# Low parts of x on GpSimd: other steps, and halves behind counting passes, in a fused attention and mixture-of-experts kernel

## What was changed

GpSimd's low parts of x for batches 0 and 1, and ScalarE's high parts with them, stand at steps 236 and 243 of the loop instead of 230 and 234. The low parts of batches 2 and 3 are made in two halves of 128x512 elements, each behind a wait for a fixed step of VectorE's counting: `cand` of rounds 3 and 4 for batch 2, of rounds 10 and 11 for batch 3. The second two splits of q and k (batches 2 and 3) and the second two mask sums (batches 1 to 3) have later step numbers.

```diff
--- before.py
+++ after.py
@@ -295,7 +295,8 @@
         slots += [("dn", B - 1, 0), ("dn", B - 1, 2)]
         ROUNDS = 15
         SHARED_WEIGHTS = [UNITS - 34, UNITS - 30]
-        SHARED_X = [UNITS - 26, UNITS - 22]
+        SHARED_X = [UNITS - 20, UNITS - 13]
+        LOW_ROUNDS = {2: (3, 4), 3: (10, 11)}
         EARLY = 2
 
         def passes_of(q):
@@ -724,8 +725,14 @@
 
                 pool.wait_ge(s_sxhi, b + 1)
                 wait_job(pool, "lg", b, 0)
-                x = xn2T[:, :, S * b:S * b + S]
-                pool.tensor_tensor(sx_lo[:, :, S * b:S * b + S], x, sx_hi[b % 2][:, :, :].bitcast(F32), ALU.subtract).then_inc(s_sxlo, 1)
+                if b < 2:
+                    x = xn2T[:, :, S * b:S * b + S]
+                    pool.tensor_tensor(sx_lo[:, :, S * b:S * b + S], x, sx_hi[b % 2][:, :, :].bitcast(F32), ALU.subtract).then_inc(s_sxlo, 1)
+                else:
+                    for c in range(DC):
+                        pool.wait_ge(s_top, 3 * LOW_ROUNDS[b][c] + 2)
+                        i = pool.tensor_tensor(sx_lo[:, c, S * b:S * b + S], xn2T[:, c, S * b:S * b + S], sx_hi[b % 2][:, c, :].bitcast(F32), ALU.subtract)
+                    i.then_inc(s_sxlo, 1)
 
             lowered = [0]
 
@@ -756,7 +763,7 @@
                 if s in SHARED_X:
                     shared_x_low(SHARED_X.index(s))
                 b, r = s // BATCH_STEPS + 1, s % BATCH_STEPS
-                split_at = (12, 15, 38, 42) if b > 1 else (23, 27, 38, 42)
+                split_at = (12, 15, 42, 46) if b > 1 else (23, 27, 38, 42)
                 if s == BATCH_STEPS * (B - 1) + 8:
                     for c in range(0, C, P):
                         link(pool.iota(earlier[:, :].bitcast(I32), [[1, P]], base=c + 1, channel_multiplier=0))
@@ -779,8 +786,8 @@
                 if 0 < b < B:
                     if r in split_at:
                         split(b, split_at.index(r))
-                    if r in (24, 28, 46, 50):
-                        build_am(b, (24, 28, 46, 50).index(r))
+                    if r in (24, 28, 48, 52):
+                        build_am(b, (24, 28, 48, 52).index(r))
                     if r == 32:
                         add_bias(b)
```

## The program it belongs to

```python
x = x + _L0_xattn_ref(_layernorm(x), ctx, ctx, adj, mask, Wq, bq, Wk, bk, Wv, bv, Wo, bo)
x = x + _L0_ffn_ref(_layernorm(x), gate_w, Wg, Wu, Wd, Sg, Su, Sd)

# in _L0_ffn_ref
scores = softmax(flat_x @ gate_w.T).T
topk_weight, topk_idx = top_k(scores, C)            # C = 256 of 2048 tokens, 16 experts
...
sg = hidden_states @ Sg.T
su = hidden_states @ Su.T
shared = gelu(sg) * su @ Sd.T
```

## The kernel as it stood

| | |
|---|---|
| median of 3 runs | 737.28 us |
| the profiled execution's own time | 737.82 us |
| its span | 735.9 us |
| PE busy | 702.8 us, 95% of the span |
| DVE busy | 604.8 us, 82% |
| ACT busy | 491.7 us, 67% |
| POOL busy | 242.9 us, 33% |
| mean granted TensorE clock | 0.993 |
| TensorE busy from 320 to 326 us | 6.00 us |
| wait of the score matmul at 311.93 us, for VectorE | 1.53 us |
| `xn` of L1047 at 307.94 us | 0.41 us |
| `cand` of L1214 at 383.38 us, and at 366.87 us | 0.16 us, 0.47 us |
| one counting pass of L1216, from start to the next start | 0.40 us |
| second low part in the loop (L728), from 308.75 us | 2.37 us |
| low parts in the rounds (L728), from 364.92 and 385.63 us | 2.40 us, 2.39 us |
| one high part of x on ScalarE (L870) | 1.05 us |
| end of TensorE's last shared matmul ahead of its 1.91 us wait | 387.5 us |

### Its profile

How to read it: one execution, slowest core, us unless ns; L and a number is a source line. 1 busy time by engine, 2 the same in 40 slices (tenths; PEclk the granted TensorE clock), 3 DMA queues, 4 the chain that set the end, 5 groups by cost and what they waited for, 6 DMA issues and landing times.

```text
span 735.9 us, 14861 instructions
## 1 busy us (share of the span) xinstructions
PE 702.8 (95%) x5240; PEld 564.3 (77%) x5240; DVE 604.8 (82%) x1432; ACT 491.7 (67%) x828; POOL 242.9 (33%) x235
## 2 busy tenths in 40 slices
PE   7789999999999999899998999999999999999994
PEld 4455665656666666466676789999999999999994
DVE  4888998899789898996688968888888888888752
ACT  3688898878887899894420126666666666666641
POOL 7419607270354601401100211333333333333322
PEclk9999999999999999999999999999999999999998
DMA  7684555241461324000600157677766776777522
GB/s 259 194 218 118 151 161 133 74 131 51 141 153 50 88 45 129 11 20 1 201 29 1 60 169 231 195 210 205 205 202 200 200 200 200 200 203 205 163 44 29
DMA packets 78380, 100.80 MB, mean 137 GB/s; under 512 B 5744, under 2 KB 55280, under 8 KB 78320
## 3 DMA queue, kind: packets, MB, share of 16 engines
q1 hardware_dynamic: 72176, 91.65, 41.5%
q0 software_dynamic: 6144, 8.39, 6.5%
HBM read 82.20 MB, written 17.83 MB: 136 GB/s over the span
## 4 chain that ended last, share of the span: by engine, by line
PE 77%; DVE 10%; ACT 4%; issue 4%; POOL 1%; DMA 1%; SPq 1%; DVEq 0%; POOLq 0%; ACTq 0%
PE ps_t L1362 9%; PE ps_t L1452 8%; PE ps_t L1453 7%; PE ps_t L1454 7%; PE ps_u L1373 6%; PE ps_s L1345 5%; PE ps_s L1568 4%; PE ps_s L1569 4%; PE ps_s L1570 4%; PE ps_m L1362 3%; PE ps_u L1452 2%; PE ps_u L1454 2%; PE ps_u L1453 2%; DVE sp L1004 2%; ACT sp L827 2%
## 5 line engine op out<-in xcount | busy, mean ns | idle before, releaser
L827 ACT ACTIVATE sp<-sp,mn 128x512 f32<-128x512 f32 x256 | 181.5, 722 | 40.6 <-DVE mn L1004 39.8
L1004 DVE CUSTOM_DVE_ANT_0 sp<-ps_s,am 128x512 f32<-128x512 f32 x256 | 172.0, 684 | 26.4 <-PE ps_s L1345 25.6
L1362 PEld LDWEIGHTS ps_t<-ident,sp 128*128 128x128 f32 x776 | 91.9, 141 | 54.3 <-issue 20.7
L1362 PE MATMUL ps_t<-ident,sp 128*128 128x128 f32 x776 | 117.8, 276 | 2.5 <-DVE pt L1012 1.4
L1452 PE MATMUL ps_t<-x_hi,w_hi 128*128 128x256 f32 x384 | 110.8, 288 | 0.5 <-DVE x L1112 0.5
L798 POOL DMA_INDIRECT xg<-xn_rows,idx x32 | 41.2, 1288 | 207.0 <-DVE wt L1272 202.1
L1454 PE MATMUL ps_t<-x_hi,w_lo 128*128 128x256 f32 x384 | 108.4, 282 | 0.0
L1453 PE MATMUL ps_t<-x_lo,w_hi 128*128 128x256 f32 x384 | 108.3, 282 | 0.0
L1345 PE MATMUL ps_s<-ks,qs 96*128 96x512 bf16 x256 | 97.5, 382 | 5.6 <-DVE mn L1004 3.8
L970 ACT ACTIVATE gl<-ps_t 128x256 f32<-128x256 f32 x96 | 36.9, 385 | 80.7 <-PE ps_t L1454 79.5
L371 DVE TENSOR_TENSOR w_lo<-raw,w_hi 128x1024 fp32r<-128x1024 f32 x64 | 77.9, 1218 | 0.0
(11 more groups left out here) (260 smaller groups left out, 1549.0 us busy)
## 6 DMA issues: line engine op xcount, KB each, us to landing
raw<-in_WgT SPq DMA_DIRECT2D x32, 512.0 KB, 3.5
raw<-in_WuT SPq DMA_DIRECT2D x32, 512.0 KB, 3.6
wd<-in_WdT SPq DMA_DIRECT2D x32, 512.0 KB, 4.2
q_stacks<-parts SPq DMA_DIRECT2D x48, 128.0 KB
qs<-q_stacks SPq DMA_DIRECT2D x15, 384.0 KB, 4.4
mk<-in_mask SPq DMA_DIRECT2D x14, 256.0 KB, 5.7
k_parts<-parts SPq DMA_DIRECT2D x24, 128.0 KB
am<-in_adj SPq DMA_DIRECT2D x3, 1024.0 KB, 7.5
```

Source lines behind the costliest of these rows:

```text
L827: act.activation(sp[u % SP_RING][:, :], sp[u % SP_RING][:, :], ACT.Exp, bias=mn[:, u % SP_RING:u % SP_RING + 1], scale=-1.0).then_inc(s_ex ...
L1004: dve.tensor_tensor_reduce(sp[u % SP_RING][:, :], ps_s[u % 3][:, :], am[b % 2][:, qt, :], 1.0, LARGEST, ALU.add, ALU.min, mn[:, u % SP_RIN ...
L1362: i = pe.transpose(turn_bank[s][:, P * qt:P * qt + P], sp[(4 * h + qt) % SP_RING][:, P * kt:P * kt + P], ident[:, :])
```

## Timing with the edit

Change in run time: -0.64%.

The changed kernel took 732.88 us (median of 5 runs, 732.21 to 733.68) against 736.64 us for the kernel before, now with 5 runs too: the ratio on record is 0.9936, 95% interval 0.9917 to 0.9954 (the two medians by themselves give 0.9949). By the medians it is faster by 3.8 us, by the ratio 4.7 us; the forecast was 4.3 us less.

A forecast was written before the change was run, and what follows sets the result against it. It took GpSimd's holds of VectorE to be on the path, with TensorE waiting behind them. Terms of 2.3 (loop), 1.8 and 0.2 us (rounds) sum to 4.3 off 737.3: 733.0 us, range 731.0 to 735.4.

The forecast's parts named there:

- The loop: Attention loop: two held VectorE instructions lose 1.4 + 2.0 us; 2.3 us counted as gained, since ScalarE is nearly full.
- The rounds: Counting rounds: freeing cand brings back about 1.8 us of TensorE's 1.91 us wait, plus 0.2 from the batch before.
- The later splits and mask sums: Later step numbers: no change, since GpSimd has no other instruction between those steps and its order stays the same.
- The rival: Moved high parts cost 2 us on full ScalarE, TensorE's work replaces the counts wait: 737.5 us; no separate chance given.

The follow-up runs named there:

- the first comparison: The changed kernel against the kernel before, 5 runs each: medians 732.88 and 736.64 us, ratio 0.9936 (0.9917 to 0.9954).
- 4.9 us in the second: The changed kernel run again unedited, 732.08 us (6 runs), against the kernel before, 736.96 us (11 runs): ratio 0.9936 (0.9920 to 0.9952).
- the changed kernel's second profile: Trace of the changed kernel run again with no edit: 732.08 us, ratio 0.9936; loop distance 57.18 us, rounds 36.33 us.

## Review

### Why the prediction was right

The main cause is that VectorE was held by GpSimd's subtraction of `sx_lo` at three places on the path, for 1.4 and 2.0 us in the attention loop (`rs`, a product of 128x4 numbers, and `xn`, a normalisation) and for 2.1 us in the counting rounds (`cand`, the candidates of round 10), with a fourth hold of 0.3 us at `cand` of round 3. In the profiles the loop became 2.3 us shorter and the rounds 4.0 us, of which 1.7 us are TensorE's clock. The change puts GpSimd's work where VectorE runs nothing that it holds. With only the steps in the loop moved the kernel took 0.9960 of the time before; with only the halves in the rounds it took 0.9967; with both, 0.9936. That a running GpSimd subtraction holds the instruction, and not lateness or the size of the block, is shown by the same halves released 0.4 us sooner: the four candidate steps took 1.14 to 1.25 us instead of 0.16, the rounds grew by 3.4 us, and the kernel was at 0.9970.

By the Trainium skill, SBUF — State Buffer, "Who interferes with whom", VectorE and GpSimd share one read port and one write port of SBUF, and whoever comes first keeps them for a whole instruction. A VectorE instruction contends if both its inputs are in SBUF and the one of GpSimd reads SBUF, or if it runs in a 2-port mode, a fast mode that takes the shared ports too; a reduction does not, nor does a `tensor_scalar` that also writes its accumulator. The traces agree in every form that met a subtraction: `rs` and `cand` (two SBUF inputs, 1.60 and 2.30 us) and `xn` (a `tensor_scalar` from SBUF to SBUF, 2.39 us) were held, while the counting passes (0.47 to 0.48 us inside and outside), the reduction of `theta` (0.16 us) and all that read PSUM were not.

**The loop, forecast 2.3 us.** The traces show 2.3 us, from the gathering of the last tile's statistics to the copy of `ptok` ahead of the rounds. The forecast had taken 1.1 us off the 3.4 us of the holds and put them down to ScalarE, which is full there. The size came out right partly by luck, since two things share it. ScalarE's part is 0.6 us: with GpSimd's subtractions alone moved and ScalarE's high parts left in place, the loop was 3.0 us shorter. The other 0.4 us are TensorE's: behind the last hold VectorE waited 0.41 us for a score tile before, and waits 0.84 us for the same tile now, with GpSimd alone moved as with both. The holds had covered that much of a wait for TensorE.

**The rounds, forecast 1.8 us for `cand` of round 10 and 0.2 for that of round 3.** From one `cand` to the next, round 10 took 4.52 us before and 2.38 after, round 3 took 2.69 and 2.46: 2.1 and 0.2 us. The forecast took TensorE to be busy 0.2 us past the point at which the counts would be ready; its matmuls overlap by nearly that much (0.40 us long, 0.23 apart), and the counting matmul begins 0.2 us ahead of the end of the matmul before it, so nothing was lost there. This term was 0.3 us too small.

**The clock, not forecast.** The profiled rounds gained 4.0 us, not 2.3. The other 1.7 us lie behind TensorE's wait of 1.91 us for the counts that the held `cand` of round 10 made late, where the next two rounds took 7.1 us together and now take 5.5: in the kernel before, TensorE's clock was granted at 0.52 from 391.4 to 394.7 us (1.2 GHz), and the shared layer's next eight down matmuls took 1.9 us a group of four, against 1.0 and 1.1 us in the changed kernel. The three profiles with that wait (the kernel before, both engines' steps in the loop moved alone, GpSimd alone later in the loop) all have such a stretch in the rounds; the five without it have none there, the one with four waits of 0.3 to 0.9 us among them. So the drop goes with the long wait in eight profiles; that the wait is its cause is argued from this, and how long a wait must be was not tried. The forecast stopped at the wait and did not ask what TensorE's clock did behind it.

**Where the 6.3 us of the profiles are in the times.** The medians differ by 3.8 us in the first comparison and by 4.9 us in the second; both gave a ratio of 0.9936, which is 4.7 us. The profiles differ by 2.3 and 4.0 us in the two places; without the clock's 1.7 us that is 4.6 us, inside both intervals, and 6.3 us lies beyond their edges of 6.1 and 5.9 us. The mean granted clock of each execution speaks for a drop in most executions all the same. One stretch of 3.4 us at half clock lowers the mean by 0.002 (an estimate from those two numbers), and the mean was 0.992 or less in 38 of 46 executions of the kernel before, and in 13 of 22 of the two other kernels with the 1.9 us wait, but in only 4 of 39 of the kernels without it. This is a sign and no more, since executions also differ elsewhere: the changed kernel's second profile had a stretch at 1.2 GHz near its start, and the eight profiles reach the last tile's statistics at times from 299.1 to 301.8 us, ahead of both places. What takes part of the 6.3 us back stays open. So it is partly luck, too, that a forecast without the clock's term lies so near the measured time.

**The later splits and mask sums, forecast as nothing.** No run moved them alone, but the traces bear the forecast out. GpSimd's instructions up to 299 us stand in the same order before and after, and from the eleventh to the 230th of VectorE's 256 score additions the time is 267.49 us before, 267.47 us after, and 267.46 us in the kernel with only the two steps moved, which leaves the splits and sums where they were.

**The halves.** With the subtraction whole behind one `cand`, it held the next one for 0.1 to 0.2 us, the rounds were 0.1 us longer, and the kernel took 0.9930 of before (0.9916 to 0.9943), no worse than with halves (0.9936). The place mattered, not the size.

**The rival, 737.5 us.** It was that ScalarE's moved high parts would cost 2 us on a full engine, and that TensorE's own work would take the place of the wait for the counts. It did not happen: the first is there, but worth 0.6 us, and the second is nothing.

**Holds that are left.** The changed kernel still has four of the same kind: the normalisations `xn` at 150.37, 151.84, 230.86 and 232.33 us take 0.94, 1.38, 0.94 and 1.39 us instead of 0.41, beside GpSimd's `q<-q,parts` and `parts<-q,parts`. They were there before, too. TensorE is busy for all of 148 to 155 and of 229 to 237 us, so nothing shows that moving them would gain any time.

### What to carry to other kernels

Look for VectorE instructions of few elements that take microseconds, and see what GpSimd ran at that moment: a 128x3 operation of 2.30 us is a wait in disguise, and it counts as busy time. Release GpSimd's work by a step of VectorE's own chain, so that it runs beside instructions that read PSUM, reduce or write an accumulator. First see whether TensorE waits for the held instruction: in this kernel two holds of `xn` in each of two batches brought TensorE no wait. And where a hold makes TensorE wait, look at the granted clock in the next microseconds as well as at the wait.

### What the runs showed of the hardware

A TensorE wait of 1.91 to 1.93 us, in a stretch where it was otherwise nearly always busy, was followed by a stretch of about 3.4 us at 1.2 GHz in each of three profiles (granted clock 0.52, 0.57 and 0.56 there); in the kernel before it cost 1.7 us, nearly as much as the wait itself. Four waits of 0.28 to 0.86 us within 24 us brought none.

A VectorE instruction that GpSimd's subtraction holds is not shown as waiting: it starts on time, counts as busy, and ends with the subtraction. That was so for products of 128x3 and 128x4 numbers (2.30 and 1.60 us instead of 0.16) and for a normalisation of 128x256 (2.39 us instead of 0.41).
